# Residual additions of two graph attentions: from GpSimd to VectorE, with the second attention's links spread over the step

## The edit

The residual addition moves from GpSimd (`add_elu`) to VectorE (`residual`). In the first attention it also subtracts 1, so only 1 is left to take off `b2`. The ELU no longer waits for an earlier addition. In the first attention two place links come later than before, behind row statistics; in the second, where `residual` comes in unit 0 of the next step, the statistics of the new rows come in unit 1 instead of 2, and place link 0 comes ahead of link 5 of `first`.

```diff
--- before.py
+++ after.py
@@ -422,13 +422,6 @@
                 pool.tensor_tensor(xn[q % 2][:, :, :], rows[:, :, 0:P], each(rows[:, :, P + 1], P),
                                    ALU.mult).then_inc(xn_ready, 1)
 
-            def add_elu(l, q):
-
-                rows = X[:, QG * q:QG * q + QG, 0:P]
-                pool.wait_ge(elu_done, l * NQ + q + 1)
-                pool.tensor_tensor(rows, rows, mn[q % 2][:, :].rearrange("p (g d) -> p g d", g=QG),
-                                   ALU.add).then_inc(resid_done, 1)
-
             def split_sums(q):
 
                 s = sumsT[q % 2]
@@ -445,9 +438,6 @@
 
             for l in range(2):
                 for t in range(-1, NQ + 8 + 2 * l):
-                    q = t - 4 - 2 * l
-                    if 0 <= q < NQ:
-                        add_elu(l, q)
                     if l and 0 <= t - 2 < NQ:
                         split_sums(t - 2)
                     if l and 0 <= t < NQ:
@@ -1020,9 +1010,20 @@
                         return
                     k = j % 2
                     dve.wait_ge(ex_done, l * NQ + t - 3)
-                    wait(dve, resid_done, l * NQ + t - 5)
                     dve.scalar_tensor_tensor(mn[k][:, :], ex[k][:, :], 1.0, hp[k][:, :], ALU.min,
                                              ALU.max).then_inc(elu_done, 1)
+
+                def residual(t, j):
+
+                    if not there(t, 4, NQ):
+                        return
+                    rows, more = xcols(t - 4, 0, P), mn[j % 2][:, :].rearrange("p (g d) -> p g d", g=QG)
+                    dve.wait_ge(elu_done, l * NQ + t - 3)
+                    if l:
+                        ins = dve.tensor_tensor(rows, rows, more, ALU.add)
+                    else:
+                        ins = dve.scalar_tensor_tensor(rows, more, -1.0, rows, ALU.add, ALU.add)
+                    ins.then_inc(resid_done, 1)
 
                 def take_logits(t):
                     if not there(t, 6 + 2 * l, NQ):
@@ -1147,12 +1148,12 @@
                         weigh(t, j)
                         first(t, 0)
                         negated_leaky_max(t, j, 0)
-                        place(t, 0)
                         row_stats(t, 1)
                         first(t, 1)
-                        place(t, 1)
+                        place(t, 0)
                         row_stats(t, 0)
                         first(t, 2)
+                        place(t, 1)
                         weights(t, 0)
                         row_moments(t)
                         first(t, 3)
@@ -1170,6 +1171,7 @@
                         weights(t, 2)
                         second(t, 0)
                         second(t, 1)
+                        residual(t, j)
                         weights(t, 3)
                         for n in range(2, 5):
                             second(t, n)
@@ -1199,8 +1201,11 @@
                             if u == 0:
                                 weigh_half(t - 5, 1)
                                 first(t, 1)
+                                residual(*later(l, *late)[0:2])
                             elif u == 1:
+                                row_stats(t, 1)
                                 first(t, 4)
+                                place(t, 0)
                             elif u == 2:
                                 weigh_half(t - 4, 0)
                                 first(t, 7)
@@ -1216,13 +1221,11 @@
                                 first(t, 2)
                             elif u == 1:
                                 first(t, 5)
-                                place(t, 0)
                                 place(t, 1)
                             elif u == 2:
                                 second(t, 0)
                                 weights(t, 2)
                                 place(t, 3)
-                                row_stats(t, 1)
                                 row_moments(t)
                                 add_eps(t)
                             else:
@@ -1255,7 +1258,7 @@
                 V.tensor_tensor(tvals[:, :, 0], tvals[:, :, 0], tstart[:, :], ALU.add).then_inc(tvals_done, 1)
                 if l == 0:
                     V.wait_ge(b2_in, 16)
-                    V.tensor_scalar(b2_all[:, :, :], b2_all[:, :, :], -2.0, None, ALU.add).then_inc(b2_less, 1)
+                    V.tensor_scalar(b2_all[:, :, :], b2_all[:, :, :], -1.0, None, ALU.add).then_inc(b2_less, 1)
                 V.wait_ge(tableT_done, l + 1)
                 V.tensor_copy(row_table[:, :], bank[0][0:1, 0:TB]).then_inc(rows_tabled, 1)
                 V.tensor_copy(pair_table[:, :, 0], bank[1][0:1, 0:TB])
```

## The program it belongs to

```python
def gnn(x, adj, W, a):            # per graph; the second has 4 heads
    h = x @ W
    e = leaky_relu((h @ a1)[:, :, None] + (h @ a2)[:, None, :], 0.2)
    att = softmax(where(adj > 0, e, -9e15), axis=-1)
    return elu(att @ h)

x = x + gnn(layernorm(x), adj, L0_W, L0_a)
x = x + ffn_top2(layernorm(x), L0_experts)     # 8 experts, two per row
x = x + gnn4(layernorm(x), adj, L1_W, L1_a)
x = x + ffn_top2(layernorm(x), L1_experts)
```

## Where the time went without the edit

| | |
|---|---|
| median of 3 runs | 1410.43 us (1409.03 to 1411.78) |
| profiled execution: time, span | 1417.33 us, 1415.5 us |
| granted TensorE clock, mean | 0.927 |
| busy: TensorE matmul, VectorE, ScalarE, GpSimd | 1238.0, 1221.2, 975.5, 824.4 us |
| GpSimd's addition L429 | 64 times, 1189 ns each, 76.1 us |
| VectorE's row statistics L929 | 512 times, 276 ns each, 110.1 us |

### Profiler output for the unedited kernel

One profiled execution on the slowest core, in us unless ns is written; L12 is line 12 of the kernel. 1 busy time (PEld: TensorE's weight loads), 2 busy tenths in 40 slices (PEclk: granted clock), 3 DMA queues, 4 the chain that ended last, 5 costly groups with the idle time before them and its releaser, 6 DMA issues. The chain is left out here.

```text
span 1415.5 us, 37499 instructions
## 1 busy us (share of the span) xinstructions
PE 1238.0 (87%) x10370; PEld 1146.5 (81%) x10418; DVE 1221.2 (86%) x4839; ACT 975.5 (69%) x3172; POOL 824.4 (58%) x864
## 2 busy tenths in 40 slices
PE   4888888825999999986999999999983699999997
PEld 3777777725999999985888788887882699999997
DVE  2799999957999999975899889999975599999997
ACT  3887778603666666655988888888960366666665
POOL 0156666676555555554548767877766355555554
PEclk9999999856999999997999899999975799999999
DMA  6911111111222222219200000000001122222221
GB/s 186 189 33 32 33 36 34 38 45 37 73 68 67 73 67 72 65 37 252 63 1 25 25 17 25 25 23 23 23 26 37 50 65 66 73 68 70 72 71 34
DMA packets 114407, 82.03 MB, mean 58 GB/s; under 512 B 23239, under 2 KB 105691, under 8 KB 114208
## 3 DMA queue, kind: packets, MB, share of 16 engines
q1 hardware_dynamic: 96096, 45.38, 13.2%
q0 software_dynamic: 18112, 34.27, 7.3%
HBM read 43.44 MB, written 39.66 MB: 59 GB/s over the span
## 5 line engine op out<-in xcount | busy, mean ns | idle before, releaser
L879 ACT ACTIVATE hh<-bank,wst 128x128 f32<-128x128 f32 x1240 | 353.7, 368 | 185.6 <-PE bank L706 185.6
L706 PE MATMUL bank<-xsT,wst 128*128 128x128 f32 x2480 | 331.6, 278 | 0.0
L718 PE MATMUL bank<-experts,hh 128*128 x2480 | 329.5, 276 | 1.1 <-ACT hh L879 1.1
L461 POOL DMA_INDIRECT rows_by_pair<-X,idx_rows x256 | 251.1, 981 | 98.3 <-issue 70.6
L706 PEld LDWEIGHTS bank<-xsT,wst 128*128 128x128 f32 x2480 | 305.4, 194 | 0.0
L718 PEld LDWEIGHTS bank<-experts,hh 128*128 128x128 f32 x2480 | 303.7, 193 | 1.4 <-issue 1.4
L483 POOL DMA_INDIRECT out_dram<-yo,xs x155 | 160.8, 1037 | 146.2 <-issue 80.7
L483 POOL DMA_INDIRECT between_blocks<-yo,xs x155 | 162.2, 1046 | 137.4 <-DVE yo L1301 73.3
L780 ACT ACTIVATE ps<-es,negm 128x128 f32<-128x128 f32 x512 | 164.0, 407 | 0.0
L1281 DVE COPY wst<-experts 128x258 f32 x620 | 155.5, 293 | 0.6
L1278 DVE TENSOR_SCALAR xsn<-xs 128x128 f32<-128x128 f32 x310 | 111.2, 359 | 49.6 <-DMA xs<-rows_by_pair 31.2
(11 more groups left out here) (150 smaller groups left out, 2410.1 us busy)
## 6 DMA issues: line engine op xcount, KB each, us to landing
xs<-rows_by_pair SPq DMA_DIRECT2D x310, 66.5 KB
X<-in_x_dram SPq DMA_DIRECT2D x32, 256.0 KB, 4.0
X<-between_blocks SPq DMA_DIRECT2D x32, 256.0 KB, 4.0
experts<-in_L_ffn_W_dram SPq DMA_DIRECT2D x32, 128.0 KB, 2.6
rows_by_pair<-X,idx_rows POOLq DMA_INDIRECT x256, 2.3
between_blocks<-yo,xs POOLq DMA_INDIRECT x155
out_dram<-yo,xs POOLq DMA_INDIRECT x155
rows_by_pair<-no_row SPq DMA_DIRECT2D x1, 1862.0 KB, 15.3
```

The lines of the kernel that those rows point to most:

```text
L461: pool.indirect_dma_start(rows_dram, bass.IndirectOffsetOnAxis(ap=idx_rows[l][:, n:n + 1], axis=0), X[:, n, :], None).then_inc(scattered, 16)
L706: mm = pe.matmul(HH_[k][:, c * P:(c + 1) * P], wst[k][:, c // 2, (c % 2) * P:(c % 2 + 1) * P], xsT[k % 2][:, :], start=True, stop=True)
L718: mm = pe.matmul(y, hh[k % 2][:, 2 * e + c, :], w2_c.rearrange("p a d -> p (a d)"), start=(c == 0), stop=(c == 1))
L879: ins = act.activation(hh[k % 2][:, c, :], HH_[k][:, c * P:(c + 1) * P], func, bias=wst[k][:, c // 2, HID + c % 2:HID + c % 2 + 1])
```

## Measured

The kernel now needs 2.7% less time.

The changed kernel takes 1372.43 us (median of 4 runs, 1370.58 to 1373.61) against 1409.79 us of the kernel before (now the median of 4 runs): a ratio of 0.973, 95% interval 0.9704 to 0.9756, or 37.4 us less. The forecast was 1397 us, 1386 to 1409; the direction was right and the gain about three times as large as forecast.

A forecast was written before the change was run, and what follows sets the result against it. VectorE was taken to set the pace in the first attention, with VectorE and TensorE both nearly full in the second. First: -0.97 + 0.78 - 0.2 = -0.4 us a step, -12.5 us over 32; second: -1 us; expected 1397 us, 1386 to 1409.

The forecast's parts named there:

- the price of the addition on VectorE in the first attention: First attention: an added elementwise pass of the ELU's shape, 0.68 us, plus perhaps 0.1 us waiting on the ELU: +0.78 us a step.
- the gain from taking it off GpSimd in the second: Second attention: removing GpSimd's addition credited with only some 0.5 us a step, as GpSimd keeps its splits and scaling.
- the reordering of the second attention: Second attention: later place links and earlier statistics give back about as much as the addition's net cost (0.7 added against 0.5).
- That VectorE is held while GpSimd adds: First attention: GpSimd's addition holds back two small multiplications, alternating by step; removing it saves about 0.97 us of each step.
- The later place links: First attention: placing them later hides most of L1124's 3.1 us wait in 100 us (0.26 us a step); summed as -0.2.
- The second attention: All terms there (0.5 us a step credited, 0.7 added, reordering giving back) sum near zero: -1 us.

## Looking back

### Why the prediction was too small

The forecast was 12.5 us less in the first attention, 1 us less in the second, 1397 us in all. Measured: 1372.4 us, 37.4 us less. Two terms of the sum failed: the price of the addition on VectorE in the first attention (0.78 us a step forecast, 0.48 measured), and the gain from taking it off GpSimd in the second (0.5 us a step forecast, 1.0 measured: 0.8 of holding and 0.2 of waiting). The main cause is that GpSimd's addition held VectorE, the engine that sets the pace in both attentions, for longer than the addition costs on VectorE itself: 0.98 against 0.48 us a step in the first attention, 0.8 against 0.6 in the second. With only the first attention changed the kernel ran 21.9 us faster than before (1386.45 against 1408.35); with both additions on VectorE and the second attention's order left as it was it ran another 14.2 us faster (1372.25); the reordering of the second attention adds nothing (1372.43).

**That VectorE is held while GpSimd adds: right.** In the first attention the two small multiplications behind the ELU, one in every step in alternation, fell from 1176 and 1179 ns to 224 and 170: 0.98 us a step, where 0.97 was forecast. In the kernel before, the two lines below stand in the first attention (start, duration in us), GpSimd's addition first and then VectorE's:

```profile
180.87 1.18 POOL L429 TENSOR_TENSOR X<-X,mn 128x512 f32<-128x512 f32 x1 [1.13 <-DVE mn L1024]
```

```profile
180.70 0.22 DVE L1075 TENSOR_TENSOR eq<-l,lm 128x64 f32<-128x64 f32 x1
180.95 1.18 DVE L1077 TENSOR_TENSOR eq<-eq,cst 128x64 f32<-128x64 f32 x1
182.16 0.22 DVE L1079 TENSOR_REDUCE c<-eq 128x8 f32<-128x64 f32 x1
```

The 64-column multiplication L1077 begins 0.08 us behind GpSimd's addition and ends at 182.13, 0.08 us behind its end at 182.05; its neighbour L1075 of the same shape, which began before the addition, takes 0.22. With a useless addition on GpSimd put back into the changed kernel, which nothing waits for, the kernel took 50.6 us more. The ELU of the kernel before also waited for an earlier addition by GpSimd; that wait cost nothing, as the only idle time ahead of its 64 ELUs, 2.4 us in all, was for ScalarE. The Trainium skill (SBUF — State Buffer, section "Who interferes with whom") says that a VectorE instruction with two inputs in SBUF contends with a GpSimd instruction that reads SBUF, and that one with at most one does not unless it runs in a mode that uses both of VectorE's ports. The traces agree: in the kernel before, L1077 with both inputs in SBUF took 1176 ns on average; with only the first attention changed, the row statistics L929, with one input in SBUF, ran 24 times wholly inside GpSimd's scaling between 780 and 980 us and took 272 ns, no more than the 274 of their average there.

**What the addition costs on VectorE: too high.** I had 0.68 us for its duration and 0.1 for waiting on the ELU. With the addition left out of the changed kernel a step of the first attention is 0.48 us shorter (7.54 to 7.06). The changed kernel's timeline shows why:

```profile
124.45 0.22 DVE L1078 TENSOR_TENSOR eq<-eq,cst 128x64 f32<-128x64 f32 x1
124.59 0.68 DVE L1025 SCALAR_TENSOR_TENSOR X<-mn,X 128x512 f32<-128x512 f32 x1
125.19 0.21 DVE L1080 TENSOR_REDUCE c<-eq 128x8 f32<-128x64 f32 x1
125.44 0.17 DVE L1082 TENSOR_TENSOR code<-c 128x8 f32<-128x8 f32 x1
```

From L1078's start to L1080's is 0.74 us. Such links depend on one another and follow at about 0.25 us with nothing between (L1080 to L1082), so the addition costs 0.49: records of neighbours overlap by 0.08 us, and the addition fills a wait between dependent links. The term of the sum that failed in the first attention is this one: -0.97 + 0.78 should have been near -0.97 + 0.48, and moving the addition alone did take 0.52 us off a step (8.26 to 7.74).

**The later place links: right in size.** Moving them alone takes 0.30 us off a step of the first attention (8.26 to 7.96) where 0.2 was forecast, and 0.20 more beside the moved addition (7.74 to 7.54). Of the 0.30 some 0.1 is not theirs: six of the 22 steps before took 8.8 to 9.1 us, at a granted TensorE clock of 0.81, where steps of the same kind at the full clock took 8.6. At the full clock the links alone bring these to 8.2 us, every second step, which is 0.2 a step. In all a step lost 0.72 instead of 0.4 us, and the stretch of the first attention 19.6 instead of 12.5 us.

**The second attention: the step that failed most.** I credited 0.5 us a step of holding against 0.7 us of addition, and left the rest to the reordering. That came to 1 us less in all; the addition's move alone took 13.1 us off the stretch (374.9 to 361.8). VectorE's groups with the second attention still as before (first attention changed, 780 to 980 us, 16 steps):

```profile
L978 DVE SCALAR_TENSOR_TENSOR es<-bank,rel 128x512 f32<-128x512 f32 x64 | 43.6, 682 | 4.3 <-ACT rel L767 4.3
...
L969 DVE SCALAR_TENSOR_TENSOR negm<-nmx 128x4 f32<-128x4 f32 x64 | 14.2, 222 | 0.0
...
L1074 DVE SCALAR_TENSOR_TENSOR l<-oh,lm 128x64 f32<-128x64 f32 x8 | 8.2, 1029 | 0.0
...
L952 DVE TENSOR_SCALAR X<-X 128x8 f32<-128x8 f32 x16 | 4.9, 306 | 0.6
L1121 DVE TENSOR_TENSOR num<-is_first,EX 128x16 f32<-128x16 f32 x8 | 3.2, 396 | 0.0
```

The same lines of code with the addition moved and nothing else of the second attention changed (750 to 950 us):

```profile
L968 DVE SCALAR_TENSOR_TENSOR es<-bank,rel 128x512 f32<-128x512 f32 x66 | 45.1, 684 | 1.2
...
L959 DVE SCALAR_TENSOR_TENSOR negm<-nmx 128x4 f32<-128x4 f32 x66 | 8.6, 130 | 0.0
...
L1133 DVE TENSOR_TENSOR slm<-slm,pc 128x224 f32<-128x224 f32 x8 | 4.9, 615 | 0.0
...
L942 DVE TENSOR_SCALAR X<-X 128x8 f32<-128x8 f32 x17 | 3.0, 175 | 0.6
...
L1062 DVE SCALAR_TENSOR_TENSOR l<-oh,lm 128x64 f32<-128x64 f32 x9 | 2.4, 270 | 0.0
L1109 DVE TENSOR_TENSOR num<-is_first,EX 128x16 f32<-128x16 f32 x8 | 2.1, 268 | 0.0
```

L1074 becomes L1062, L969 becomes L959, L952 becomes L942, L1121 becomes L1109. Held beyond their free durations (0.21, 0.130, 0.175 and 0.166 us) the first four cost 6.5, 5.9, 2.1 and 1.8 us in 16 steps, 1.0 us a step. One such hold is seen directly:

```profile
851.86 1.20 POOL L429 TENSOR_TENSOR X<-X,mn 128x512 f32<-128x512 f32 x1
```

```profile
852.12 1.03 DVE L1074 SCALAR_TENSOR_TENSOR l<-oh,lm 128x64 f32<-128x64 f32 x1
```

After the move some 0.2 us a step is left (L1133 at 615 instead of 332 ns, smaller ones in L1062 and L1109). So the move frees 0.8 us of holding, and the wait of L978 for ScalarE shrinks by 0.2 us a step (4.3 to 1.2 us), against 0.60 us for the addition (from its start to that of the next instruction): -0.4, and the step went from 12.49 to 12.10. I had read a single held line, L1061, and guessed the rest; four held lines together were twice that, one of them (L969, four times a step) by only 0.09 us on average, though single ones took 0.71. GpSimd's splits and scaling hold VectorE too; without the addition ahead of them they meet other instructions: L952 is free then, and L1121, now L1109, nearly always.

**The reordering of the second attention: no gain by itself.** The forecast let it give back what the addition cost. Put back to its old place in the changed kernel it changed nothing (1372.25 and 1372.43 us); made alone, with GpSimd still adding, it lengthened the second attention's stretch from 374.9 to 424.2 us, where VectorE waits for GpSimd's addition, queued behind four indirect DMAs, and TensorE's granted clock fell to 0.79 between 800 and 960 us. In the changed kernel it puts the comparison L1076 under GpSimd's scaling (start, duration in us):

```profile
849.02 1.05 POOL L422 TENSOR_TENSOR xn<-X 128x512 f32<-128x512 f32 x1
```

```profile
849.02 1.12 DVE L1076 TENSOR_TENSOR eq<-l,lm 128x64 f32<-128x64 f32 x1
```

L1076, one in every second step, so takes 1123 ns on average between 800 and 960 us, where it takes 225 with the old order: 0.45 us a step of holding that the reordering brings in. The product L1133 is spared in exchange (389 instead of 615 ns). The step is 12.26 us with the reordering and 12.10 without, the stretch 361.8 and 361.4 us.

**TensorE's clock: a small part.** In the profiled execution before, some steps of the second attention took 13 to 14 us. One of them, in stretches of 1 us (columns: TensorE, its weight loads, VectorE, ScalarE, GpSimd busy, then the granted clock):

```profile
861.00:862.00 1.00, 0.48 (x5) 0.37 (x4) 0.90 (x5) 1.00 (x5) 0.89 (x1) 1.00 0.00 0
862.00:863.00 1.00, 0.01 (x1) 0.01 (x1) 1.00 (x6) 1.00 (x4) 0.70 (x2) 1.00 0.20 68
863.00:864.00 1.00, 1.00 (x7) 0.76 (x8) 1.00 (x4) 0.81 (x2) 0.69 (x2) 0.74 0.01 0
864.00:865.00 1.00, 1.00 (x7) 1.00 (x6) 1.00 (x6) 1.00 (x5) 0.74 (x1) 0.50 0.20 68
865.00:866.00 1.00, 1.00 (x7) 0.84 (x6) 0.91 (x2) 1.00 (x4) 0.96 (x1) 0.50 0.21 68
866.00:867.00 1.00, 1.00 (x11) 0.99 (x9) 0.18 (x1) 1.00 (x4) 0.97 (x1) 0.55 0.20 68
867.00:868.00 1.00, 1.00 (x10) 0.84 (x10) 0.55 (x4) 1.00 (x4) 0.92 (x3) 1.00 0.00 0
```

TensorE waited 1.5 us for VectorE's L978, and from 863 to 867 us it was granted half its clock, 1.2 instead of 2.4 GHz, for most of the time. In the changed kernel the longest such wait between 770 and 880 us is 0.9 us and the clock is 1.00 there. But the kernel with the second attention unchanged had waits of 1.3 us and a clock of 1.00 from 780 to 980 us, and it was still 14 us slower than with the addition moved; so these falls account for the slow profiled execution before (stretch 383.7 against 374.9 us), and not for the gain. Why that execution fell more often is open. In the first attention the granted clock was 0.92 before and 0.98 after (72 to 254 and 72 to 237 us). Pairs of steps that no fall had lengthened went there from 7.70 and 8.58 to 7.21 and 7.74 us: 0.67 of the 0.72 us by which the mean step fell.

### What to carry to other kernels

An elementwise pass moved off a full VectorE onto GpSimd can cost more than it saves: list every VectorE instruction with two inputs in SBUF, compare its mean between stages where GpSimd works and where it doesn't, and add up all the excess, the small ones that run many times too (here 0.8 to 1.0 us a step freed, for a pass that costs 0.5 to 0.7). Look again after the change: what GpSimd still does can hold instructions that were free before, as it held L1076 here. Price an added pass by the distance between the starts of its neighbours, not by its record, and put it between two links that depend on one another, where part of it is free. Move a reader earlier only together with the writer that it waits for.

### What the runs showed of the hardware beyond that

Who comes first matters, and either side can be held: when VectorE's own addition began just ahead of GpSimd's (122.52 and 122.57 us, with a useless addition on GpSimd put into the changed kernel), VectorE's took its usual 0.69 us and GpSimd's stretched from about 1.04 to 1.54 us. And a VectorE instruction with one SBUF input was slow in the same way: with only the first attention changed, adding a constant to 8 columns of `X` took about 0.44 us where GpSimd's scaling ran into it and 0.175 where not (0.306 in the mean of 16), and 0.175 us in the mean once GpSimd's addition was gone and it came at another time.
